# Heavy-count, count and head-bias products over 128 rows with zeroed rest; query and key dots in two column tiles by turns

### What is the reference?

```python
# L0, graph part, three times (Wp, Wl, Wr differ)
h = relu(x @ Wp.T + bp)
agg = segment_sum(h[src], dst) ; cnt = segment_sum(1, dst)
x = (agg / maximum(cnt, 1)) @ Wl.T + bl + x @ Wr.T      # then relu and layer norm, twice
# L1, linear attention of 8 heads
q, k = sigmoid(q), sigmoid(k)
sink_incoming   = 1 / (((q + EPS) * (k.sum(2) + EPS)).sum(-1) + EPS)
source_outgoing = 1 / (((k + EPS) * (q.sum(2) + EPS)).sum(-1) + EPS)
# later the same with sums weighted by these two: conserved_sink, conserved_source
# L1, graph part, end of its head
h = relu(relu(layernorm(...)) @ W2 + b2)
```

### What was edited?

Four kinds of products change their shape.

The 36 products of `heavy_rows` with `heavy_c`, the three of ones with `heavy_c`, and the ten of ones with the bias go over all 128 rows. For this `heavy_c`, `heavy_h` and `heavy_h3` are zeroed once in full by POOL, `heavy_c` after the scatters at unit 4 and the other two before the cast of unit 6; DVE waits for that before it writes rows 0 to 15. The count product now meets each heavy row twice, in its two copies, and takes ones of 0.5 (a new column pair of `ones_r`). The bias stands in rows 0 to 63 (high) and 64 to 127 (low), each 1/64 of the sum.

The dots and shifts take 32 columns of `blkQ` and `blkK` in place of 40, with the sums at 0 in both. Products with `blkQ` write PSUM partitions 0 to 31, those with `blkK` partitions 32 to 63. In the jobs that do both, the two take turns within the loop over feature blocks.

```diff
-        ones_r = sb("ones_r", [128, 2], F32R)
+        ones_r = sb("ones_r", [128, 4], F32R)
...
-        heavy_rows = [heavy_h[0:16, 128 * m:128 * m + 128] for m in range(3)] + [heavy_h3[0:16, :]]
+        heavy_rows = [heavy_h[:, 128 * m:128 * m + 128] for m in range(3)] + [heavy_h3[:, :]]
...
-                    pe.matmul(o, lhsT=heavy_rows[i % KC], rhs=heavy_c[0:16, c0:c0 + w], start=False, stop=True,
+                    pe.matmul(o, lhsT=heavy_rows[i % KC], rhs=heavy_c[:, c0:c0 + w], start=False, stop=True,
...
-                pe.matmul(o, lhsT=ones_r[0:8, 0:1].to_broadcast([8, 128]), rhs=heavy_c[0:8, c0:c0 + w], start=False,
+                pe.matmul(o, lhsT=ones_r[:, 2:3].to_broadcast([128, 128]), rhs=heavy_c[:, c0:c0 + w], start=False,
...
+            def quarter(o, blk):
+                return o[32:64] if blk is blkK else o[0:32]
+
             def shift_job(i, blks):
-                o = begin(("shift", i))[0:40, 0:2]
-                for blk in blks:
-                    for c in range(KC):
-                        last = pe.matmul(o, lhsT=blk[:, c, :], rhs=epsc.to_broadcast([128, 2]),
-                                         start=(blk is blks[0] and c == 0), stop=(blk is blks[-1] and c == KC - 1),
-                                         skip_group_check=True)
+                o = begin(("shift", i))[:, 0:2]
+                for c in range(KC):
+                    for blk in blks:
+                        last = pe.matmul(quarter(o, blk), lhsT=blk[:, c, 0:32], rhs=epsc.to_broadcast([128, 2]),
+                                         start=c == 0, stop=c == KC - 1, skip_group_check=True)
...
-                o = begin(name)[0:40, 0:w]
-                for p, (blk, xT) in enumerate(pairs):
-                    for c in range(KC):
-                        last = pe.matmul(o, lhsT=blk[:, c, :], rhs=xT[:, c, c0:c0 + w], start=(p == 0 and c == 0),
-                                         stop=(p == len(pairs) - 1 and c == KC - 1), skip_group_check=True)
+                o = begin(name)[:, 0:w]
+                for c in range(KC):
+                    for blk, xT in pairs:
+                        last = pe.matmul(quarter(o, blk), lhsT=blk[:, c, 0:32], rhs=xT[:, c, c0:c0 + w], start=c == 0,
+                                         stop=c == KC - 1, skip_group_check=True)
...
-                    pe.matmul(o, lhsT=ones_r[0:64, 1:2].to_broadcast([64, TP]), rhs=HH[0:64, 1, 0:D], start=False, stop=True,
+                    pe.matmul(o, lhsT=ones_r[:, 1:2].to_broadcast([128, TP]), rhs=HH[:, 1, 0:D], start=False, stop=True,
...
-            act.activation(ones_r[:, 1:2], ones2[:, 1:2], ACT.Copy, scale=1.0 / 32)
+            act.activation(ones_r[:, 1:2], ones2[:, 1:2], ACT.Copy, scale=1.0 / 64)
+            act.activation(ones_r[:, 2:4], ones2[:, 0:2], ACT.Copy, scale=0.5)
...
-            act.activation(HH[0:64, 1, 0:D], row("gnnb2")[0:64, :], ACT.Copy).then_inc(hg_high, 1)
+            act.activation(HH[:, 1, 0:D], rows[:, ROW_SLOT["gnnb2"], :], ACT.Copy).then_inc(hg_high, 1)
...
                 o = mx_wait(dve, (f"h{l}", 0))
+                dve.wait_ge(zeroed, 19)
                 own(dve.tensor_copy(heavy_h[0:16, :], o[0:16, 0:384]))
...
             dve.wait_ge(heavy_ready, 1)
+            dve.wait_ge(zeroed, 17)
             dve.tensor_tensor(heavy_c[0:16, :], heavy_raw, heavy_top[32:48, :].bitcast(F32), ALU.subtract)\
...
-            head_block(2, acc12, blkK, 32)
+            head_block(2, acc12, blkK, 0)
...
-                own(dve.tensor_tensor(HH[32:64, 1, 0:D], rows[32:64, ROW_SLOT["gnnb2"], :], HH[32:64, 1, 0:D].bitcast(F32),
+                own(dve.tensor_tensor(HH[64:128, 1, 0:D], rows[64:128, ROW_SLOT["gnnb2"], :], HH[64:128, 1, 0:D].bitcast(F32),
...
+                elif u == 6:
+                    pool.memset(heavy_h[:, :].bitcast(F32), 0.0).then_inc(zeroed, 1)
+                    pool.memset(heavy_h3[:, :].bitcast(F32), 0.0).then_inc(zeroed, 1)
...
+                    pool.memset(heavy_c[:, :].bitcast(F32), 0.0).then_inc(zeroed, 1)
```

More of the change, by code:

```diff
@@ L1872, in stream_dve @@
             weighted("bq", A1c, acc12)
-            head_block(3, acc12, blkK, 32)
+            head_block(3, acc12, blkK, 0)
             shift_out(1)
```

### Where does the old version spend its time?

How to read it: one execution, slowest core, us unless ns; L and a number is a source line. 1 busy time by engine, 2 the same in 40 slices (tenths; PEclk the granted TensorE clock), 3 DMA queues, 4 the chain that set the end, 5 groups by cost and what they waited for, 6 DMA issues and landing times.

```text
span 1645.9 us, 23879 instructions
## 1 busy us (share of the span) xinstructions
PE 1503.3 (91%) x9035; PEld 1200.8 (73%) x9035; DVE 985.0 (60%) x1759; ACT 439.5 (27%) x842; POOL 307.0 (19%) x193
## 2 busy tenths in 40 slices
PE   4798887888999999999999899998999999698998
PEld 3677777777776877777777787886866779386665
DVE  7878778869964493258426666677324454662333
ACT  4423111122231120122013343334412511432222
POOL 1000002144203004002201021213112101003665
PEclk9899999999999999999999999999999999898999
DMA  5122223342221001002100010100100294528343
GB/s 159 45 65 95 94 93 144 113 156 78 95 101 64 1 13 58 26 2 94 52 1 32 21 52 26 52 26 26 44 34 15 70 214 123 198 63 298 53 76 40
DMA packets 52280, 123.91 MB, mean 75 GB/s; under 512 B 8561, under 2 KB 28936, under 8 KB 45038
## 3 DMA queue, kind: packets, MB, share of 16 engines
q1 hardware_dynamic: 17863, 71.59, 13.3%
q10 hardware_dynamic: 24454, 40.56, 7.7%
q0 software_dynamic: 9856, 10.28, 3.5%
HBM read 92.87 MB, written 40.22 MB: 81 GB/s over the span
## 4 chain that ended last, share of the span: by engine, by line
PE 76%; DVE 12%; issue 4%; DMA 3%; ACT 3%; POOL 1%; PEld 0%; DVEq 0%; ACTq 0%; PEldq 0%; POOLq 0%
PE ps L634 9%; PE ps L635 9%; PE ps L636 9%; PE ps L2273 6%; PE ps L692 5%; PE ps L694 4%; PE ps L645 4%; PE ps L646 4%; PE ps L647 4%; PE ps L3040 3%; PE ps L3062 2%; PE ps L972 2%; PE ps L840 2%; DMA d_w<-arena 2%; PE ps L2188 1%
## 5 line engine op out<-in xcount | busy, mean ns | idle before, releaser
L634 PE MATMUL ps<-wslot,XH 128*125 128x512 f32 (+1 forms) x520 | 204.4, 393 | 5.6 <-DVE XL L1462 3.9
L635 PE MATMUL ps<-wslot,XH 128*125 128x512 f32 (+1 forms) x520 | 202.6, 390 | 0.0
L636 PE MATMUL ps<-wslot,XL 128*125 128x512 f32 (+1 forms) x520 | 202.1, 389 | 0.0
L2927 POOL CAST wslot<-arena 128x2048 fp32r<-128x2048 f32 x25 | 47.6, 1906 | 755.4 <-PEq L3008 384.9
L645 PE MATMUL ps<-XH,wslot 128*128 128x500 f32 (+1 forms) x336 | 123.2, 367 | 14.6 <-DVE XL L1462 7.5
L1467 DVE TENSOR_TENSOR arena<-ps,arena 125x512 f32<-125x512 f32 x150 | 98.2, 685 | 58.7 <-PE ps L636 47.0
L692 PE MATMUL ps<-CTr,Hhi 125*128 125x500 f32 (+1 forms) x360 | 125.0, 361 | 0.0
L646 PE MATMUL ps<-XH,wslot 128*128 128x500 f32 (+1 forms) x336 | 121.9, 363 | 0.0
L647 PE MATMUL ps<-XL,wslot 128*128 128x500 f32 (+1 forms) x336 | 121.1, 361 | 0.0
L634 PEld LDWEIGHTS ps<-wslot,XH 128*125 128x125 f32 x520 | 97.5, 187 | 31.3 <-DVE XL L1462 4.3
L2273 PE MATMUL ps<-arena 125*128 x1330 | 94.8, 225 | 27.2 <-DVE arena L2547 23.4
(11 more groups left out here) (453 smaller groups left out, 3044.0 us busy)
## 6 DMA issues: line engine op xcount, KB each, us to landing
arena<-in_units SPq DMA_DIRECT2D x29, 1024.0 KB, 4.8
arena<-in_units SPq DMA_DIRECT2D x8, 2048.0 KB, 10.8
d_w<-arena ACTq DMA_DIRECT2D x10, 625.0 KB
d_wt<-arena ACTq DMA_DIRECT2D x10, 625.0 KB, 3.9
rows<-in_rows ACTq DMA_DIRECT2D x22, 256.0 KB, 3.9
d_kv<-V SPq DMA_DIRECT2D x20, 250.0 KB
arena<-d_kv SPq DMA_DIRECT2D x20, 250.0 KB
arena<-d_wt ACTq DMA_DIRECT2D x2, 2187.5 KB
```

The lines of the kernel that those rows point to most:

```text
L634: pe.matmul(o, lhsT=xh[:, k, s], rhs=H4[:, k, 0:nw], start=k == 0, stop=False, skip_group_check=True)
L635: pe.matmul(o, lhsT=xh[:, k, s], rhs=L4[:, k, 0:nw], start=False, stop=False, skip_group_check=True)
L636: last = pe.matmul(o, lhsT=xl[:, k, s], rhs=H4[:, k, 0:nw], start=False, stop=k == K - 1, skip_group_check=True)
```

### What were the times without the change?

| | |
|---|---|
| median of 3 runs | 1641.88 us (1640.42 to 1648.68) |
| profiled execution | 1647.91 us, of it span 1645.9 us |
| granted PE clock, mean | 0.969 of full |
| PE busy | 1503.3 us, 91% of the span |
| PE weight loads busy | 1200.8 us, 73% |
| DVE, ACT, POOL busy | 985.0, 439.5, 307.0 us |

### Faster or slower?

The kernel now needs 1.4% less time.

| | before | changed |
|---|---|---|
| median | 1644.62 us of 4 runs (1640.42 to 1648.68) | 1623.39 us of 4 runs (1621.48 to 1630.62) |
| ratio | | 0.9861, 95% interval 0.9839 to 0.9883 |
| span of the profiled execution | 1645.9 us | 1620.9 us |

The ratio makes 0.0139 x 1644.62 = 22.9 us faster; the forecast was 23.2 us. The medians themselves differ by 21.2 us, which is inside the interval of the ratio (0.0022 x 1644.62 = 3.6 us to either side). As a time, the forecast of 1618.7 us is 4.7 us under the measured 1623.39; 2.7 us of that are the kernel before, whose median was 1641.88 us when the forecast was made and 1644.62 with a fourth run. The span was forecast at 1622.7 us and came out at 1620.9.

A forecast was written before the change was run, and what follows sets the result against it. PE was taken to bound the kernel, with 76% of the chain. Gains of 13.8 + 1.15 + 0.1 + 8.1 = 23.2 us off the 1641.88 us median gave 1618.7 us, range 1614.5 to 1629.

The forecast's parts named there:

- What bounds it: Whole kernel: PE holds 76% of the chain that ended last; its start-to-start distances are the price.
- Heavy products: Aggregation: 36 products over 16 rows each lose a fixed gap when given 128 rows; gain 13.8 us.
- Count products: Three count products over 8 rows lose the same gap, on the path; gain 1.15 us.
- Shift products: Shift products shrink from 40 to 32 weight columns; gain under 0.1 us.
- Dots: Three query-and-key jobs: two column tiles overlap, 48 passes fall from 16.82 to 8.7 us; gain 8.1 us.
- A: Rival at the query-and-key dots: column tiles don't overlap, dots gain 0; 1626.8 us in all; chance 0.18.
- B: Rival at the dots: serial passes with exposed weight loads, 2.9 us more; 1629.7 us in all; chance 0.06.
- Who is late next: After the dots: DVE's subtraction ready by 1234.7, PE arrives at 1238.6; slack 4 us, all 8.1 us arrive.
- Head: Message head: ten bias products over 64 rows save 4.0 us of PE time, mostly becoming waiting; gain 0.1 us.
- POOL and the waits: Three new POOL memsets (1.3, 0.4, 0.2 us) and two new DVE waits are covered; together 0.
- The clock: Router's first group: twelve products may change clock level, 2.7 us at most either way; in the range, not the sum.

The follow-up runs named there:

- the layers with 128, 96 and 64 rows: Changed kernel with the heavy product over 128 rows in layer 0, 96 in layer 1, 64 in layer 2; 1625.96 us in one run.
- the kernel with four tiles: Changed kernel plus source and sink dots by chunk in three column tiles, first dots of chunks 0 and 1 in four; 1611.17 us against 1646.68, ratio 0.9795.

### Why was the prediction right?

**What bounds it:** right. Every stretch in which PE was quicker and nobody else stood before a wait passed its gain on; the one with a wait, the head, passed nothing on.

**Heavy products:** 13.8 us forecast, 13.7 measured in the table, 13.5 to 13.6 where the clock was as before. The step from the 96-row product of another stage to this one was right, and the layers with 128, 96 and 64 rows show it: rows are the cause, with the switch between 64 and 96. **Count products:** 1.15 forecast, 1.1 measured. **Shift products:** forecast "under 0.1 us", measured 0.3 to 0.4 us: I thought of fewer weight columns and not of the overlap, which these 16 passes get too; the chain holds them 0.35 us in the changed kernel and 0.70 with the dots in one tile.

**Dots:** 8.1 us forecast, 8.4 measured. The direction was right, A and B fall. Two small terms were wrong: I let the second tile trail by a pass, which left a half pass over at the end. The starts show query and key pass beginning 7 ns apart and each pair 0.42 us after the last, so nothing is left over and the whole is exactly half. B was the rule of the Trainium skill, "TensorE: Matmul & The Clock Gate", Part 3 (The mechanism), that a weight load overlaps a running matmul only when the row groups differ. All tiles here have the same rows, and the loader put in two or four blocks between passes that went on without a hole: the trace disagrees with it for column tiles. What "TensorEngine Tiling (Array Packing)" in the Trainium skill says under Key Properties, that tiles of one mode work independently and in parallel, agrees with the trace, with 8.42 for 16.82 us as its size here.

**Who is late next:** right. The last subtraction of DVE began within the 1.60 us from 1218.58, so all were ready by 1220.2, and PE came at 1223.01. The first of the three subtractions, 500 of their 1250 columns, was done two fifths of the way, near 1219.2, and the first spreading product needs no more: by this estimate the slack is 3.8 us; the working had 4. In the kernel with four tiles the first spreading product comes at 1217.5, with the dots 3.4 us shorter: there DVE's subtractions begin at 1216.27, so this slack is nearly used up.

**Head:** 0.1 us forecast, nothing measured: from the first head product of tile 8 to the second group's router it is 10.97 us before and 10.99 after. The amount was right, the place of the wait was not: I wrote that the wait before the router grows by 3 us. It stayed (6.33 us), and 4.50 - 1.76 = 2.7 us appeared ahead of it, at the transposition L988, which waits for ACT. The mechanism is the same, work whose results are taken at another engine's pace, but I had looked at one wait of PE in that stretch and not at the first. Nor did DVE run without pause through it, as I wrote: at 1387.59 (1411.45 before) it had waited 3.04 us (3.05) for ACT, which was busy with four tiles, so ACT and DVE set the pace in turn.

**POOL and the waits:** right. 1.15, 0.42 and 0.20 us for the memsets (1.3, 0.4 and 0.2 forecast), and PE passes from the count products to L634 at 466.67 without a wait.

**The clock:** it was in the range and not in the sum. I had placed 2.7 us at the router's first group alone, "either way". But before the change its twelve products were already 0.42 us apart throughout (granted clock 0.50 from 1422 to 1427), so they could only get quicker. After, seven are 0.42 us apart and the rest 0.23, and the group takes 4.05 us instead of 4.96; in the second group it is the other way round, 4.96 us instead of 3.97, and nothing is left of it. Besides, the trace has +2.5, -1.5, -0.8 and +1.2 us in four untouched stretches; only the -1.5 is shown to be the clock's. Repeated runs may cancel such terms in part, which would put the ratio's 22.9 us nearer to the forecast than the 25.0 us of the spans; no run shows that. That the forecast of the whole meets the ratio to 0.3 us is partly luck: the interval of the ratio is 3.6 us to either side, the medians give 21.2 us, and the two sets of runs gave 0.9861 and 0.9846. The terms, each read in its own stretch, are the better evidence.

### What carries over to other kernels?

Look for products over few rows between full ones, and price them by the distance between starts, not by their printed duration: here each of them at 64 rows or fewer cost 0.37 to 0.4 us extra at 250, 500 and 512 columns, and padding its rows with zeros to 96 or 128 took that away. Products whose output needs at most 32 partitions can share the array in column tiles, and if two, three or four independent streams of equal length are to be had, their time divided by that number here (with unequal ones it was the time of the longest); keep runs of one tile short in the order of issue. Either gain reaches the end only where PE is what the others wait for, so find the first wait of PE behind the edit before counting it.

### What did the hardware show that was not expected?

- PE doesn't keep column tiles in the order of issue: with four query and four key products in turn, the two tiles still ran at once, one four passes (1.7 us) behind the other, 10.2 us for all in place of 8.4 alternating and 16.8 in one tile.
- Three and four column tiles in plain float32 overlap as fully as two: 24 passes in 3.4 us and 32 passes in 3.38 us, with 0.15 us of loading for four blocks.
- The price of a short product sits on both of its sides, beyond the usual distance about 0.1 us before it, 0.2 us after it and 0.1 us after the next, and its sum is the same at 250 and 500 columns.
- The 16-column pick products, over 125 rows, show no such gap next to 128-column ones (502.50, 502.73, 502.96 us in the changed kernel): few columns in an fp32r product cost nothing here, few rows do.
